# Splitting the first input block in two and moving two blocks' normalisation from VectorE to ScalarE

### What is the reference?

```python
def _layernorm(x, axis=-1, eps=1e-05):
    m = jnp.mean(x, axis=axis, keepdims=True)
    v = jnp.var(x, axis=axis, keepdims=True)
    return (x - m) / jnp.sqrt(v + eps)
...
            keys = x @ Wk + bk
            queries = x @ Wq + bq
            values = x @ Wv + bv
            alr = MAX_ALR * jax.nn.sigmoid(x @ Wlr + blr).reshape(-1)
...
            grads = jax.grad(loss_fn)(params)
...
            new_params = jax.tree_util.tree_map(adamw, params, grads)
            retrieved = _lmm(new_params, queries)
...
    x = x + _layernorm(_L0_attn_ref(_layernorm(x, axis=-1), ...), axis=-1)
    x = x + _layernorm(_L0_ffn_ref(_layernorm(x, axis=-1), ...), axis=-1)
```

### Which lines change?

The first block of x comes in two transfers of two tiles each, each with its own semaphore, statistics, reciprocal root, normalisation, pair of transposes and copy to `xnT`. Blocks 2 and 3 are no longer normalised by VectorE: it computes a `neg_shift` (minus mean times reciprocal root) from the statistics, and ScalarE writes the four normalised tiles with scale and bias. ScalarE does block 2 behind the first sigmoid, ahead of its copy of block 1, and block 3 behind its copy of the first `h1` transposes. VectorE takes the statistics of block 3 where it normalised that block before. TensorE multiplies the first block by Wv and W1 ahead of the transposes of block 1, and its warm-up has 25 transposes in place of 28.

```diff
@@ -158,6 +158,8 @@
 
 
         x_in = [sem(f"x_in{i}") for i in range(NB)]
+        x_first = [sem(f"x_first{i}") for i in range(2)]
+        x_shift, xn_act = sem("x_shift"), sem("xn_act")
         early_in, late_in, fw1_in, fw2_in = (sem(n) for n in ("early_in", "late_in", "fw1_in", "fw2_in"))
         out_done = sem("out_done")
 
@@ -214,7 +216,7 @@
                 if 0 <= b < NB:
                     yield what, b
 
-        TURNS = [("x", 0), ("x", 1), ("x", 2)]
+        TURNS = [("xa", 0), ("x", 0), ("x", 1), ("x", 2)]
         for w in range(NB + 1):
             TURNS += [step for step in wave(w) if step[0] in ("x", "k", "h1", "dz2", "dz1")]
 
@@ -227,7 +229,7 @@
         def turn(kind, b):
             return TURNS.index((kind, b))
 
-        WARM_UP = 28
+        WARM_UP = 25
         Q_BANK = (1, 2)
 
 
@@ -287,7 +289,9 @@
             def load_x(b):
                 sp.dma_start(tok(x_tok, b), tok(x_v, b)).then_inc(x_in[b], 16)
 
-            load_x(0)
+            for h in range(2):
+                where = slice(h * HALF, h * HALF + HALF)
+                sp.dma_start(x_tok[:, where, :], x_v[:, where, :]).then_inc(x_first[h], 16)
             sp.dma_start(early_sb[:], early).then_inc(early_in, 16)
             load_x(1)
             load_x(2)
@@ -326,10 +330,10 @@
                                    minus_half[:, 0:where.stop - where.start],
                                    ALU.pow).then_inc(rstd_ready[ln], 1)
 
-            rsqrt(LX, 0)
-            rsqrt(LX, 1)
-            rsqrt(LX, 2)
-            rsqrt(LX, 3)
+            rsqrt(LX, 0, slice(0, HALF))
+            rsqrt(LX, 1, slice(HALF, TB))
+            for b in range(1, NB):
+                rsqrt(LX, b + 1, slice(TB * b, TB * b + TB))
             pool.memset(lg[:], NO_MATCH).then_inc(rest_ready, 1)
             pool.memset(chosen[:], NO_MATCH).then_inc(rest_ready, 1)
             pool.memset(b2_raw[:], 0.0).then_inc(b2_zeroed, 1)
@@ -380,8 +384,19 @@
                     last = pe.transpose(bank[7][:, i * P:(i + 1) * P], pieces(i), ident[:])
                 last.then_inc(tr_mm, 1)
 
+            def first_x(h):
+                pe.wait_ge(xn_ready, h + 1)
+                if h:
+                    pe.wait_ge(tr_out, 1)
+                for i in range(HALF):
+                    last = pe.transpose(bank[7][:, i * P:(i + 1) * P], xn_tok[:, h * HALF + i, :], ident[:])
+                last.then_inc(tr_mm, 1)
+
             def feature_major_x(b):
-                pe.wait_ge(xn_ready, b + 1)
+                if b == 1:
+                    pe.wait_ge(xn_ready, 3)
+                else:
+                    pe.wait_ge(xn_act, b - 1)
                 transposed("x", b, lambda i: xn_tok[:, TB * b + i, :])
 
             def token_major(kind, source, b, ready):
@@ -454,12 +469,13 @@
 
             pe.wait_ge(ident_ready, 1)
             keep_clock(6, WARM_UP)
-            feature_major_x(0)
+            first_x(0)
+            first_x(1)
             pe.wait_ge(early_in, 16)
             k_product(0)
+            v_product(0)
+            z1_product(0)
             feature_major_x(1)
-            z1_product(0)
-            v_product(0)
             k_product(1)
             feature_major_x(2)
             steps = {
@@ -668,6 +684,13 @@
             def xnT_out(b):
                 transposed("x", b, cut(xnT, b).rearrange("p (t d) -> p t d", d=P))
 
+            def x_norm(b):
+                act.wait_ge(x_shift, b - 1)
+                for t in tiles(b):
+                    last = act.activation(xn_tok[:, t, :], x_tok[:, t, :], ACT.Identity,
+                                          scale=rstd[:, LX, t:t + 1], bias=neg_shift[:, t:t + 1])
+                last.then_inc(xn_act, 1)
+
             def kT_out(b):
                 act.wait_ge(k_mm, b + 1)
                 copy(cut(kT, b), bank[1][:], kT_ready, bias=col(BK))
@@ -700,11 +723,15 @@
 
             act.wait_ge(half_ready, 1)
             act.activation(gb_tmp[:, 0:1], minus_half[:, 0:1], ACT.Sigmoid).then_inc(table_ready, 1)
-            xnT_out(0)
+            for h in range(2):
+                act.wait_ge(tr_mm, h + 1)
+                act.activation(xnT[:, h * HALF * P:(h + 1) * HALF * P], bank[7][:, 0:HALF * P],
+                               ACT.Identity).then_inc(tr_out, 1)
             act.wait_ge(early_in, 16)
             kT_out(0)
+            sig1_out(0)
+            x_norm(2)
             xnT_out(1)
-            sig1_out(0)
             nsig1_out(0)
             kT_out(1)
             xnT_out(2)
@@ -721,6 +748,8 @@
                 for what, b in wave(w):
                     if what in steps:
                         steps[what](b)
+                    if (what, b) == ("h1", 0):
+                        x_norm(NB - 1)
 
             def silu1(p):
                 act.wait_ge(rz1_mm, p + 1)
@@ -845,14 +874,29 @@
                                              scale[:, t:t + 1], ALU.subtract, ALU.mult)
                 return last
 
+            def first_stats(h):
+                dve.wait_ge(x_first[h], 16)
+                where = slice(h * HALF, h * HALF + HALF)
+                run(statistics(LX, range(where.start, where.stop), lambda i, t: x_tok[:, t, :]))
+                plus_eps(LX, where)
+
+            def first_norm(h):
+                dve.wait_ge(rstd_ready[LX], h + 1)
+                normalise(LX, range(h * HALF, h * HALF + HALF), xn_tok, x_tok, rstd[:, LX, :]).then_inc(xn_ready, 1)
+
             def x_stats(b):
                 dve.wait_ge(x_in[b], 16)
                 run(statistics(LX, tiles(b), lambda i, t: x_tok[:, t, :]))
                 plus_eps(LX, span(b))
 
             def x_norm(b):
-                dve.wait_ge(rstd_ready[LX], b + 1)
+                dve.wait_ge(rstd_ready[LX], b + 2)
                 normalise(LX, tiles(b), xn_tok, x_tok, rstd[:, LX, :]).then_inc(xn_ready, 1)
+
+            def x_negative_shift(b):
+                dve.wait_ge(rstd_ready[LX], b + 2)
+                dve.scalar_tensor_tensor(out=neg_shift[:, span(b)], in0=mv[:, LX, span(b), 0], scalar=-1.0,
+                                         in1=rstd[:, LX, span(b)], op0=ALU.mult, op1=ALU.mult).then_inc(x_shift, 1)
 
             def layer1(b):
 
@@ -926,13 +970,14 @@
                                                 op0=ALU.mult, op1=ALU.add)
                 last.then_inc(ready, 1)
 
-            x_stats(0)
+            first_stats(0)
+            first_stats(1)
+            first_norm(0)
+            first_norm(1)
             x_stats(1)
-            x_norm(0)
             x_stats(2)
             x_norm(1)
-            x_stats(3)
-            x_norm(2)
+            x_negative_shift(2)
             dve.wait_ge(early_in, 16)
             for w in range(NB + 1):
                 if w < NB:
@@ -940,7 +985,8 @@
                 if w:
                     layer1_back(w - 1)
                 else:
-                    x_norm(NB - 1)
+                    x_stats(NB - 1)
+                    x_negative_shift(NB - 1)
                 if w < NB:
                     target(w)
                     layer1_slope(w)
```

### What did one profiled run look like?

One profiled execution on the slowest core, in us unless ns is written; L12 is line 12 of the kernel. 1 busy time (PEld: TensorE's weight loads), 2 busy tenths in 40 slices (PEclk: granted clock), 3 DMA queues, 4 the chain that ended last, 5 costly groups with the idle time before them and its releaser, 6 DMA issues.

```text
span 186.0 us, 3109 instructions
## 1 busy us (share of the span) xinstructions
PE 168.9 (91%) x1036; PEld 136.4 (73%) x1036; DVE 137.1 (74%) x541; ACT 95.4 (51%) x165; POOL 25.2 (14%) x36
## 2 busy tenths in 40 slices
PE   6589999998999798996999999999999999999950
PEld 6334455666655367995999998998999998989940
DVE  0989998997766828399356979866979775458574
ACT  3059776765575597242725435725426725346300
POOL 1450000000031700024000025100026000002011
PEclk9999999999999999999999999999999999999995
DMA  4991000000000000000000000100000100000101
GB/s 140 310 314 42 5 4 0 0 0 2 4 0 0 0 0 2 4 0 0 0 4 0 2 0 4 56 0 0 5 0 0 59 2 0 0 4 2 56 0 56
DMA packets 3423, 4.99 MB, mean 27 GB/s; under 512 B 336, under 2 KB 1744, under 8 KB 3408
## 3 DMA queue, kind: packets, MB, share of 16 engines
q1 hardware_dynamic: 3408, 4.81, 8.2%
HBM read 3.76 MB, written 1.05 MB: 26 GB/s over the span
## 4 chain that ended last, share of the span: by engine, by line
PE 72%; DVE 17%; ACT 3%; issue 2%; DMA 2%; POOL 1%; SPq 0%; DVEq 0%; ACTq 0%
PE bank L372 66%; PE bank L380 4%; DVE stats L831 3%; DMA x_tok<-in_x_dram 2%; DVE xnT L1083 2%; DVE mv L834 1%; DVE xn_tok L988 1%; PE bank L525 1%; DVE xn_tok L844 1%; PE bank L516 1%; DVE h_tok L844 1%; ACT L753 1%; DVE xnT L1094 1%; DVE xnT L1114 1%; DVE xnT L1066 1%
## 5 line engine op out<-in xcount | busy, mean ns | idle before, releaser
L1083 DVE SCALAR_TENSOR_TENSOR xnT<-bank,w_tok,xnT 128x128 f32<-128x128 f32 x124 | 34.9, 345 | 24.4 <-PE bank L372 23.8
L325 POOL TENSOR_TENSOR rstd<-vpe,minus_half 128x4 f32<-128x4 f32 (+1 forms) x24 | 21.8, 913 | 116.5 <-DVE vpe L839 105.3
L372 PE MATMUL bank<-z_hi,fW_hi 128*128 128x512 f32 x64 | 27.8, 434 | 0.3 <-ACT alrT L649 0.3
L372 PE MATMUL bank<-z_hi,fW_lo 128*128 128x512 f32 x64 | 25.0, 390 | 0.0
L372 PE MATMUL bank<-z_lo,fW_hi 128*128 128x512 f32 x64 | 25.0, 393 | 0.0
L372 PEld LDWEIGHTS bank<-fW_sb,sig 128*128 128x128 f32 x192 | 23.0, 192 | 0.7
L372 PE MATMUL bank<-fW_sb,sig 128*128 128x128 f32 x192 | 23.2, 275 | 0.0
L772 ACT ACTIVATE sig<-bank,early_sb 128x512 f32<-128x512 f32 x24 | 16.1, 687 | 10.5 <-PE bank L372 10.4
L372 PEld LDWEIGHTS bank<-fW_sb,k_tok 128*128 128x128 f32 x160 | 19.4, 191 | 0.8
L372 PEld LDWEIGHTS bank<-fW_sb,h1T 128*128 128x128 f32 x160 | 19.4, 191 | 0.8
L372 PE MATMUL bank<-fW_sb,k_tok 128*128 128x128 f32 x160 | 19.5, 275 | 0.0
(11 more groups left out here) (128 smaller groups left out, 266.9 us busy)
## 6 DMA issues: line engine op xcount, KB each, us to landing
x_tok<-in_x_dram SPq DMA_DIRECT2D x4, 256.0 KB, 4.3
fW_raw<-in_fW_dram SPq DMA_DIRECT2D x1, 1024.0 KB, 9.8
out_dram<-xn_tok SPq DMA_DIRECT2D x3, 256.0 KB, 2.5
early_sb<-in_early_dram SPq DMA_DIRECT2D x1, 268.0 KB, 3.8
late_sb<-in_late_dram SPq DMA_DIRECT2D x1, 264.0 KB, 4.7
b_raw<-in_late_dram SPq DMA_DIRECT2D x16, 4.0 KB
out_dram<-xn_tok SPq DMA_DIRECT2D x2, 128.0 KB, 1.9
fW_sb<-in_fW_dram SPq DMA_DIRECT2D x1, 0.5 KB, 12.1
```

Of the source, the lines that this page charges most:

```text
L325: pool.tensor_tensor(rstd[:, ln, where], vpe[:, ln, where], minus_half[:, 0:where.stop - where.start], ALU.pow).then_inc(rstd_ready[ln], 1)
L372: return pe.matmul(out_, lhsT, rhs, start=start, stop=stop)
L1083: last = dve.scalar_tensor_tensor(out=y_tok[:, t, :], in0=bank[Y_BANK[m % len(Y_BANK)]][:, i * P:(i + 1) * P], scalar=w_tok[:, t, e:e + 1] ...
```

### What were the times without the change?

| | before |
| --- | --- |
| median of 3 runs | 188.84 us (187.68 to 188.96) |
| profiled execution, its own time | 187.79 us |
| span of the profiled execution | 186.0 us |
| mean granted TensorE clock | 0.99 |
| TensorE matmul (PE) busy | 168.9 us, 91% |
| VectorE (DVE) busy | 137.1 us, 74% |
| ScalarE (ACT) busy | 95.4 us, 51% |
| GpSimd (POOL) busy | 25.2 us, 14% |
| chain that ended last, by engine | PE 72%, DVE 17%, ACT 3%, issue 2%, DMA 2%, POOL 1% |

### What happened to the run time?

Slower: a run takes 0.67% more time than it did.

The change made the kernel slower by a little: 189.52 us (median of 20 runs, 188.66 to 190.83) against 187.89 us (median of 20 runs, 187.56 to 190.16, the three shown earlier among them). The ratio to before is 1.0067, with a 95% interval of 1.0046 to 1.0088, which is 0.67% or about 1.26 us (0.0067 × 187.89). It is not the quotient of the two medians, which lie further apart, by 1.63 us or 0.87%. The profiled executions stand 1.7 us apart in span: 187.7 us after, 186.0 before.

A forecast was written before the change was run, and what follows sets the result against it. Three engines handing work to each other bound the first 21 us, then TensorE; a shorter front, taken back by VectorE and ScalarE, summed to +0.5 us. Predicted 189.3 us, range 187.5 to 190.8, with 0.74 for within 1%.

The forecast's parts named there:

- all is decided before the gradient product: From 21.53 us, when the first block's second-layer gradient reaches TensorE, the chain is nearly all TensorE; only that start matters.
- the front gets 1.2 to 1.7 us shorter: Start of the kernel: first product, first sigmoid and h1 start 1.2 to 1.7 us earlier, with two tiles at a time.
- The first reciprocal root: In the front, with two tiles at a time: it starts about 0.7 us earlier, the second transfer's statistics running under it.
- VectorE's statistics and its wait for GpSimd's root eat the gain: Block 3 on VectorE: statistics about 1.5 us plus 1.03 standing still for the root, about 2.7 instead of 1.1.
- ScalarE's two passes, about 1.2 us each, move `alr`: Four tiles a pass at 0.4 us each, some overlap; second pass moves alr from 18.64 to about 20, gradient product to 22.0-22.3.
- the first pass eat the front's gain: First ScalarE pass delays block 1's copy and block 2's transposes, so the first second-layer product gains nothing.
- The sum: Whole kernel: gradient product from 21.53 to about 22.0 to 22.3 us, in sum +0.5 us.

### Why the prediction came out right, which term was too small, and where luck helped

The prediction was 189.3 us, slightly slower; 189.52 us was measured, 0.67% slower. The main cause of the outcome: the normalisation of two blocks now stands on ScalarE, in series with that engine's other outputs, on the path to the first product of the second layer's gradient (the gradient product, for short). Each pass of four tiles takes 1.53 us of that path. With both passes put back on VectorE and the rest of the change kept, the kernel took 187.15 us, 0.35% below the executions of before at a like clock (0.85% below all of them); the full change is 0.67% above before. The stretch from the first product of the kernel to the gradient product was 12.61 us without the passes and 14.57 with them.

That the time came so near was luck. The 189.3 us is a loss of 0.5 us added to 188.84, the median of three runs of before. Over twenty runs that median is 187.89, 0.95 us lower, and the loss is 1.63 us by the medians. A starting point too high made up for a loss put too small.

**That all is decided before the gradient product.** Right. From its start to the end of the span it took 164.3 to 164.5 us in all the kernels compared.

**That the front gets 1.2 to 1.7 us shorter.** Nearly, by two misses that offset each other. The first product started 1.12 us earlier in the profile of the change (8.77 against 9.89), and between 0.82 and 2.09 earlier in four more profiles with the same front (9.07 to 7.80). The first sigmoid came 1.11 us earlier (11.88 against 12.99), in step with it. The first reciprocal root was forecast about 0.7 us earlier and started 1.73 earlier (4.25 against 5.98): the smaller first transfer let the statistics begin at 3.12 us and not at 4.33, which the forecast had left out. Not foreseen either was the warm-up. Two normalised tiles were there at 5.75 us, but TensorE was still at its 25 dummy transposes, and the chain runs through those until 7.01.

**That VectorE's statistics and its wait for GpSimd's root eat the gain.** This step failed as a cause. The time was spent as forecast: `vT`, VectorE's next output behind them, started at 16.76 us, 0.55 later than before, in spite of the shorter front. But it set nothing. With the statistics of block 3 moved into an idle stretch of VectorE, `vT` came 2.85 us earlier (2.46 when that run's earlier front is taken off), and the stretch to the gradient product stayed 14.57 us. VectorE only waited longer for ScalarE.

**That ScalarE's two passes, about 1.2 us each, move `alr` (the sigmoid of the learning rate) from 18.64 to about 20 us and the gradient product from 21.53 to 22.0 to 22.3.** The mechanism was right and the size too small: `alr` started at 21.05, the gradient product at 23.34. A pass is 1.53 us on the path and not 1.2, since a tile with scale and bias per partition takes 488 ns and not the 405 of the pass it was reckoned from, a later one with a bias alone; four times that difference is 0.33 us. The Trainium skill, "ScalarE: Activation LUTs", section "What ACT_TABLE_LOAD costs", states that each such operand adds about 93 ns and that consecutive activations overlap by about as much. The trace agrees: 83 ns between the two forms, and four tiles in 1.64 us, which is four times 0.488 less three overlaps of 0.10.

The larger part of the miss lies ahead of the second pass. The forecast had the first pass eat the front's gain and no more, so that the first second-layer product of the forward pass would start where it did. It started 0.71 us later (16.03 against 15.32), with TensorE idle for 2.36 us until the copy of block 1 behind that pass was done; with both passes back on VectorE that wait was 0.83. The copy of the first `h1` transposes, the output just ahead of the second pass, started 0.88 us later (17.95 against 17.07). With 1.53 of the second pass, `alr` moved by 2.41 us and not by about 1.4. From there the forecast held: before, 2.89 us lay between `alr` and the gradient product, now 2.29, so 0.60 us of slack were used up and 1.81 reached the product.

**The sum.** At the gradient product the profiles differ by +1.81 us, where the forecast had +0.5 to +0.8. As differences between kernels: 1.12 won in front; 0.97 lost with the first block in two parts and the new order of the products (12.61 us from the first product to the gradient product with both passes back on VectorE, against 11.64 before); 0.61 more with the first pass on ScalarE and 1.35 with the second. The 0.97 belongs to the kernel without the passes, whose chain runs through VectorE; in the change VectorE waited 1.90 us for the first sigmoid, and the chain from there runs through ScalarE. So these are not four pieces of one chain. The profile's 1.7 us is near the 1.63 between the medians; the ratio's 1.26 is smaller, and the executions of before spread from 187.56 to 190.16 us.

### What carries over to other kernels?

Moving work to an engine that is half idle over the span says little about the stretch where it lands: ScalarE was 52% busy in the mean over the changed kernel, and the two passes still stood at full length on the path, because their place in its fixed order was ahead of outputs that others waited for. Before moving, follow the receiving engine's order from the new work to the next output that ends a wait, and price the work in its exact form (operands per partition included). Where an engine works longer, ask whether it then waits for someone else anyway; here 2.46 us on VectorE were worth nothing. And do not expect the full length of a pass back when it is taken off: with block 3 back on VectorE the stretch was 1.35 us shorter, with block 2 back as well 0.61 more, because TensorE and then VectorE set it.

### What did the runs show of the hardware?

The 25 warm-up transposes took 5.51 us in one profile of the changed kernel, 5.60 in another, 4.53 with both passes back on VectorE; the 28 of before took 4.82, and 5.42 in the kernel before with the two passes on ScalarE. Two rows show it, of the change and then of the change with both passes back on VectorE:

```profile
1.51 5.51 PE L468 MATMUL bank<-ident 128*128 128x128 f32 x25 [1.51 <-POOL ident L320]
```

```profile
1.51 4.53 PE L465 MATMUL bank<-ident 128*128 128x128 f32 x25 [1.51 <-POOL ident L320]
```

A warm-up counted in transposes therefore ends at a time that varied by 1 us here, and once the work behind it is ready before that, the start varies with it. From 3.5 to 4.5 us TensorE had 6 of these transposes in either profile, from 4.5 to 5.5 us 7 in the change and 10 with both passes back: they take up a faster pace at different times. The granted clock reads 1.00 in all these stretches, so that a late rise of the clock is the reason isn't shown by it. The Trainium skill, "TensorE: Matmul & The Clock Gate", Part 1, states that the moment of the rise differs from run to run, because the chip's watch on activity doesn't start with the kernel; the differing lengths of the same 25 transposes agree with that.

The granted clock fell to 0.50, 1.2 GHz, for the slices from 10 to 16 us of the profile of the kernel before with the two passes on ScalarE, in which TensorE had stood idle for 2.23 us before its first transposes, and two products that else take 1.10 us took 2.04. The kernel before has a like idle time of 2.13 us and no such fall in its profile; its executions differ in mean clock, from 0.975 to 0.993, and in time, from 187.54 to 190.57 us. In the changed kernel TensorE stands idle for 2.36 us up to 14.63 us, and the clock does not fall; with 18 warm-up transposes in place of 25, the same idle time of 2.36 us was followed by a clock of 0.80 from 16 to 18 us and 0.50 from 18 to 20. What decides between the two is not shown.
